# Seven of 416 gather slots of a graph layer fetched row by row by the queues of SP and ACT

### What does this kernel compute?

```python
def _L2_gnn_ref(feats_n, edges, weight):
    hs, ts = (edges[0], edges[1])
    n = feats_n.shape[0]
    deg = jax.ops.segment_sum(jnp.ones_like(hs, dtype=feats_n.dtype), hs, num_segments=n)
    sqrt_d_inv = deg ** (-0.5)
    scaled = sqrt_d_inv[:, None] * feats_n
    agg = jax.ops.segment_sum(scaled[ts], hs, num_segments=n)
    msg = sqrt_d_inv[:, None] * agg
    out = msg @ weight.T
    return jax.nn.relu(out)
```

### Which lines change?

In groups 12, 24, 36 and 48 of the third layer SP's queue, and in groups 18, 30 and 42 ACT's queue, fetches the eighth slot in place of POOL. The slot's 128 indices are copied to one partition, loaded into registers in sixteens, and each row is a DMA of its own with a register address. Each queue has two slot buffers; slot i waits until the group of slot i-2 is summed. TensorE waits for the rows of such a group on a semaphore of its own.

```diff
+        BY_ROW = [range(12, NG, 12), range(18, NG, 12)]
+        row_regs = [[eng.alloc_register(f"row{q}_{k}") for k in range(16)] for q, eng in enumerate((nc.sync, nc.scalar))]
+        ROWI = A2[0:1, 0:2048].bitcast(I32)
...
+            s_ix = [sem(f"{tag}_ix{q}") for q in range(2)]
+            s_byrow = [[sem(f"{tag}_byrow{q}{k}") for k in range(2)] for q in range(2)]
+            row_b = [[A2[:, 2048 + 256 * q + 128 * k:2176 + 256 * q + 128 * k] for k in range(2)] for q in range(2)]
...
+            def rows_one_by_one(eng, q):
+
+                groups = BY_ROW[q]
+                at = 1024 * q
+                for i, n in enumerate(groups):
+                    s = n * G + G - 1
+                    eng.dma_start(ROWI[0:1, at + i * P:at + (i + 1) * P], idx[:, s:s + 1]).then_inc(s_ix[q], 16)
+                eng.wait_ge(s_ix[q], 16 * len(groups))
+                for i, n in enumerate(groups):
+                    if i >= 2:
+                        eng.wait_ge(s_sum, groups[i - 2] + 1)
+                    for p0 in range(0, P, 16):
+                        eng.load(row_regs[q], ROWI[0:1, at + i * P + p0:at + i * P + p0 + 16])
+                        for k in range(16):
+                            r = eng.snap(row_regs[q][k], min_val=0, max_val=NP - 1)
+                            eng.dma_start(row_b[q][i % 2][p0 + k:p0 + k + 1, :], table[ds(r, 1), :]).then_inc(s_byrow[q][i % 2], 16)
...
-                        for k in range(G):
+                        for k in range(G - 1 if by_row(n) else G):
...
+                if not l1:
+                    @block.sync
+                    def _(sp):
+                        rows_one_by_one(sp, 0)
+
+                    @block.scalar
+                    def _(a):
+                        rows_one_by_one(a, 1)
...
-                        pe.wait_ge(s_rows[n % 4], 16 * G * (n // 4 + 1))
+                        pe.wait_ge(s_rows[n % 4], 16 * taken(n))
+                        rows = [rows_b[n % 4][:, k, :] for k in range(G)]
+                        if by_row(n):
+                            q, i = by_row(n)
+                            pe.wait_ge(s_byrow[q][i % 2], 16 * P * (i // 2 + 1))
+                            rows[G - 1] = row_b[q][i % 2]
```

More of the change, by code:

```diff
@@ L1335, in gather_sum, with by_row, taken @@
             s_sa, s_so = sem(f"{tag}_sa"), sem(f"{tag}_so")
+            s_ix = [sem(f"{tag}_ix{q}") for q in range(2)]
+            s_byrow = [[sem(f"{tag}_byrow{q}{k}") for k in range(2)] for q in range(2)]
+            row_b = [[A2[:, 2048 + 256 * q + 128 * k:2176 + 256 * q + 128 * k] for k in range(2)] for q in range(2)]
+            def by_row(n):
+                if not l1:
+                    for q, groups in enumerate(BY_ROW):
+                        if n in groups:
+                            return q, groups.index(n)
+                return None
+            def taken(n):
+                return sum(G - 1 if by_row(k) else G for k in range(n % 4, n + 1, 4))
+            def rows_one_by_one(eng, q):
[13 more added lines that the diff above has]
+                            eng.dma_start(row_b[q][i % 2][p0 + k:p0 + k + 1, :], table[ds(r, 1), :]).then_inc(s_byrow[q][i % 2], 16)
             mid_b = [A2[:, 7000 + 208 * k:7208 + 208 * k].bitcast(F16) for k in range(KL1)]
@@ L1381, in _ @@
                         pe.wait_ge(s_oh, n + 1)
-                        pe.wait_ge(s_rows[n % 4], 16 * G * (n // 4 + 1))
+                        pe.wait_ge(s_rows[n % 4], 16 * taken(n))
[4 more added lines that the diff above has]
+                            rows[G - 1] = row_b[q][i % 2]
                         for k in range(G):
-                            last = pe.matmul(psf[:, ds(tiles[k], P)], oh_b[n % 2][:, k * P:(k + 1) * P], rows_b[n % 4][:, k, :],
+                            last = pe.matmul(psf[:, ds(tiles[k], P)], oh_b[n % 2][:, k * P:(k + 1) * P], rows[k],
                                              start=False, stop=False, skip_group_check=True)
```

### What does the profiler show before the change?

One profiled execution on the slowest core, in us unless ns is written; L12 is line 12 of the kernel. 1 busy time (PEld: TensorE's weight loads), 2 busy tenths in 40 slices (PEclk: granted clock), 3 DMA queues, 4 the chain that ended last, 5 costly groups with the idle time before them and its releaser, 6 DMA issues. The chain is left out here.

```text
span 3292.8 us, 37389 instructions
## 1 busy us (share of the span) xinstructions
PE 1730.2 (53%) x9926; PEld 1430.6 (43%) x9926; DVE 1978.4 (60%) x5423; ACT 1575.5 (48%) x3077; POOL 2081.3 (63%) x2164
## 2 busy tenths in 40 slices
PE   1255665756556666643333335365565554556554
PEld 1244654645434444423333333354554433445443
DVE  5767678867677777741111114367667655766765
ACT  0144755743379888820000001376676515667663
POOL 3567777770067777747777771677777327777770
PEclk9656767767788888876565657687787776777776
DMA  3532333332232222211122113444454234444440
GB/s 90 105 82 67 85 79 76 83 74 72 76 85 53 53 53 53 53 50 53 52 53 53 53 52 40 142 134 129 128 138 127 57 93 130 130 127 137 128 127 28
DMA packets 176426, 279.98 MB, mean 85 GB/s; under 512 B 52488, under 2 KB 105985, under 8 KB 176231
## 3 DMA queue, kind: packets, MB, share of 16 engines
q0 software_dynamic: 82992, 199.20, 23.6%
q1 hardware_dynamic: 92400, 76.80, 8.7%
q10 hardware_dynamic: 838, 1.60, 0.2%
HBM read 253.05 MB, written 25.20 MB: 84 GB/s over the span
## 5 line engine op out<-in xcount | busy, mean ns | idle before, releaser
L1351 POOL DMA_INDIRECT A<-tab,A x832 | 789.4, 949 | 457.9 <-issue 253.0
L1559 POOL DMA_INDIRECT A<-tab,i x832 | 792.9, 953 | 428.1 <-issue 250.7
L1384 PE MATMUL ps<-A 128*128 128x128 f32 x1664 | 348.3, 394 | 515.8 <-DMA A<-tab,A 511.2
L726 POOL DMA_INDIRECT A<-tab,A x465 | 474.3, 1020 | 191.7 <-issue 140.8
L1384 PEld LDWEIGHTS ps<-A 128*128 128x128 f32 x1664 | 321.3, 296 | 551.8 <-issue 551.8
L1406 DVE TENSOR_SCALAR A<-iota_row,A 128x128 f32<-128x128 f32 x416 | 89.9, 306 | 432.0 <-PE ps L1384 419.2
L1648 PE MATMUL ps<-A 128*128 128x132 f32 x1664 | 267.6, 326 | 147.7 <-ACT A L1596 138.7
L1648 PEld LDWEIGHTS ps<-A 128*128 128x128 f32 x1664 | 246.8, 231 | 191.1 <-issue 190.7
L1630 PE MATMUL ps<-A 128*128 x1664 | 268.2, 328 | 54.3 <-ACT A L1579 52.8
L1630 PEld LDWEIGHTS ps<-A 128*128 128x128 f32 x1664 | 252.4, 240 | 65.4 <-issue 62.2
L493 ACT ACTIVATE SM<-SM 128x25 f32<-128x25 f32 x3 | 0.7, 225 | 566.7 <-DVEq L414 566.7
(11 more groups left out here) (419 smaller groups left out, 3658.3 us busy)
## 6 DMA issues: line engine op xcount, KB each, us to landing
A<-dl_dram SPq DMA_DIRECT2D x104, 256.0 KB
A<-tab,A POOLq DMA_INDIRECT x1297, 2.5
hid<-dl_dram SPq DMA_DIRECT2D x59, 256.0 KB, 3.4
A<-tab,i POOLq DMA_INDIRECT x832, 2.8
tab<-A SPq DMA_DIRECT2D x5, 768.0 KB, 7.4
A<-tab SPq DMA_DIRECT2D x9, 384.0 KB, 6.3
tab<-A SPq DMA_DIRECT2D x2, 1536.0 KB, 5.9
tab<-A SPq DMA_DIRECT2D x5, 512.0 KB, 6.6
```

Of the source, the lines that this page charges most:

```text
L726: g.indirect_dma_start(out=ring_b[n % NR0][:, k, 0:WA0], out_offset=None, in_=tab0, in_offset=bass.IndirectOffsetOnAxis(ap=i0[:, s:s + 1], ...
L1351: g.indirect_dma_start(out=rows_b[n % 4][:, k, :], out_offset=None, in_=table, in_offset=bass.IndirectOffsetOnAxis(ap=idx[:, s:s + 1], axis=0)
L1384: last = pe.matmul(psf[:, ds(tiles[k], P)], oh_b[n % 2][:, k * P:(k + 1) * P], rows_b[n % 4][:, k, :], start=False, stop=False, skip_group ...
L1559: g.indirect_dma_start(out=rows_b[n % NROW][:, k, :], out_offset=None, in_=tab3, in_offset=bass.IndirectOffsetOnAxis(ap=i3[:, s:s + 1], ax ...
```

### How fast was the old version?

| | us |
|---|---|
| time, median of 3 | 3305.16 |
| lowest and highest | 3296.59, 3306.45 |
| the profiled execution's own time | 3294.66 |
| its span | 3292.8 |
| POOL busy in the span | 2081.3 (63%) |
| gathers of L1351, both layers: busy | 789.4 (832 instructions) |
| TensorE products of L1384, both layers: busy | 348.3 (1664 instructions) |

### Did it help?

About level: a run takes 0.28% less time than it did.

The kernel takes 3291.13 us after the change (median of 10 runs, 3282.63 to 3295.8), against 3298.56 us for the kernel before in the 10 runs that stand beside them. The ratio is 0.9972, 95% interval 0.9961 to 0.9983: 0.28% faster, or 9.2 us of 3298.56 (5.6 to 12.9 us by the interval).

The account below looks back on a forecast made before the run. The prediction took POOL's queue of gathers to bound the third layer: 7 x 1.25 = 8.7 us saved, less small losses, a net 6 to 9 us of 3305 us, gives about 3297 us, range 3284 to 3314 us.

Parts of the forecast that it names:

- What bounds the stage: Third layer: POOL's queue of gathers sets the pace; TensorE waits 331.0 us in all, POOL waits for nobody.
- The gross gain: Third layer: seven of 416 gathers leave POOL, one every 1.25 us, so the stage ends 8.7 us earlier.
- The cost of a row: SP's and ACT's queues, third layer: a row takes 0.5 to 0.8 us against 0.94 us available, so both keep up.
- The way to the slower side: SP's queue: a row costs say 1.1 us, buffers stop POOL, about 3375 us; slower by over 0.3% given 0.22.
- What the rows take back: Third layer's gathers: tiny transfers on the same DMA engines may make each gather some ns longer.
- The semaphores cleared at two barriers: At two barriers: the additional semaphores are cleared there, counted among the little expected to be lost; no separate size.
- The predicted time: Whole kernel: about 3297 us from 3305 us, 0.25% faster; within 0.3% given 0.45, faster by over 0.3% given 0.33.

### Why was the prediction right, and where it missed?

The main cause of the measured 9.2 us (5.6 to 12.9) is the seven gathers that POOL no longer issues: in the third layer POOL's queue sets the pace, and each gather holds it for 1.25 us (0.94 us of work and a gap of 0.30 us). With thirteen gathers taken away the kernel took 18.1 us less (13.8 to 22.4), with thirteen slots fetched by row as well but all 416 gathered it took as long as before (ratio 0.9996, 0.9986 to 1.0007).

- **What bounds the stage.** The prediction said that TensorE waits for POOL and POOL for nobody. It held: in the trace after the change POOL has only its 0.3 us gaps, and TensorE's wait before a group with a slot by row is shorter by 1.23 us, one gather. The first-to-last start of the gathers fell from 519.9 to 512.3 us.
- **The gross gain, 7 x 1.25 = 8.7 us.** The stage became 7.6 us shorter in the trace after the change, and 9.0 us shorter when the row fetches were left out altogether. With them left out the kernel took 11.5 us less (7.3 to 15.8), which the intervals do not tell apart from the 9.2 us.
- **The cost of a row, put at 0.5 to 0.8 us.** It was 0.50 us on SP's queue, the low end of the estimate, against the 0.94 us that the schedule gives. The prediction took it from four stores of 0.32 us and loads of 0.43 us, which it called small though each moves 64 KB, and allowed for registers on top; the row's own DMA instruction takes 0.225 us, shorter than those stores. The way to the slower side, rows dearer than 0.94 us, was therefore far off: TensorE's waits before the seven groups sum to 36.3 us with the rows and to 36.2 us with the rows left out, and even with thirteen slots, some 68 us for 128 rows, the waits before these groups were as short (5.15 us). The price that the prediction gave to that way, about 3375 us, is not the sum of its own terms, 3305 - 8.7 + 85 = 3381 us before anything that TensorE makes up afterwards; no run has rows that late.
- **What the rows take back.** The prediction expected each gather to become some ns longer. In the trace after the change the pitch, the time from one gather's start to the next, went from 1.253 to 1.256 us, which over 408 pitches is 1.2 us. But with the rows left out it was 1.254 us, a third of this rise without any row; with all slots gathered and the 896 rows fetched unread it was 1.254 us and the time that of before (ratio 1.0004, 0.9995 to 1.0012), and with 1664 unread rows it was again 1.254 us. A cost above 4 us for the change's rows is excluded, and above 2.3 us for the 1664; the last 1.2 us may be one execution's scatter. This term was named on too little: a lengthening caused by the rows is not shown.
- **The semaphores cleared at two barriers.** The barriers stand behind the second layer and behind the third. VectorE is idle there, ahead of its next instruction, for 1.14 and 0.94 us before the change, 1.18 and 0.98 us after it with six more semaphores in each layer, and 1.21 and 1.01 us with ten more. The term is some 0.1 us and was rightly taken as small.
- **The predicted time.** This is the step that was off: 3297 us is 8 us below 3305.16 us, the median of the three runs at hand. Ten runs put the kernel before at 3298.56 us, so the time measured after is 3291.13 us, 6 us lower than forecast, while the difference, 0.28% against 0.25%, was met. Three runs that lie 10 us apart were too weak a base for an absolute time with an effect of 9 us. The range of 3284 to 3314 us would have held an unchanged kernel too, so the time alone says little for the mechanism. That the gain came out within 0.3% rather than above is in part luck: the interval, 0.17% to 0.39%, lies on both sides of that bound.

The Trainium skill, page "DMA: Bandwidth & Descriptors", section "Issuing engines are not separate DMA queues", says that DMAs started by different engines end up on the same 16 DMA engines and that starting them from several saves only the starting engine's time. The runs agree on the saving: what was saved is POOL's time of issue, 1.25 us a gather, and that was worth having because it was the bound. On which engines the rows ran is not shown here.

### What carries over to other kernels?

Where one queue's issue time sets the pace and not the transfers, count what a request costs that queue and move requests to idle queues, even by a far dearer route: 128 rows cost SP 64 us and spare POOL 1.25 us, and that still pays as long as the 64 us fit between two uses. Check the fit in the waits: a moved slot that comes in time makes its group's wait shorter by just one request, a late one makes it longer. Doubling the dose and fetching without using tell gain from cost more sharply than the change alone when the effect is 0.3% and runs scatter as much.

### What did the runs show of the hardware that was not expected?

A row with a register address held ACT's queue 213 ns and SP's 224 ns at least, medians 214 and 225; the longest took 463 and 348 ns. The 512 B of a row go as one packet. The packets of one stretch of 45 us (1700 to 1745 us), first in the kernel before, then in the kernel after:

```profile
DMA packets 1144, 2.37 MB, mean 53 GB/s; under 512 B 568, under 2 KB 568, under 8 KB 1143
```

```profile
DMA packets 1348, 2.45 MB, mean 54 GB/s; under 512 B 672, under 2 KB 768, under 8 KB 1344
...
q10 hardware_dynamic: 128, 0.03, 0.3%
...
q1 hardware_dynamic: 64, 0.02, 0.2%
...
A<-tab ACTq DMA_DIRECT2D x64, 0.5 KB
```

ACT issued 64 rows, and its queue shows 128 packets, two for each row; SP's queue shows 64. Of these 192 packets 96 have from 512 B to under 2 KB (768 - 672), a size that no packet had before (568 - 568), so the other packet of a row is a smaller one.

The Trainium skill, page "DMA: Bandwidth & Descriptors", section "Why a DMA increments its semaphore by 16 and not by 1", says that for a DMA from SP or ACT only the engines in use post a +1 each, and the issuing queue writes the rest of the 16 itself. The trace agrees so far as two packets, one of data and one small, are what one engine in use would leave; who wrote the other 15 is shown by no run here.

The end of the stage is slow in every trace: in each of the six kernels measured the last group starts 12.8 to 13.8 us after the one before it, where 10 us is the rule, and in the kernel after the last two start 12.34 and 13.75 us after the one before them. The DMA engines show more busy time there and move less: 0.62 of the time and 31 GB/s from 1974 to 2000 us, 0.19 and 52 GB/s in the 100 us ahead. The timeline of the kernel after:

```profile
1981.34 3.78 PE L1434 MATMUL ps<-A 128*128 128x128 f32 x16 [8.58 <-DMA A<-tab,A]
...
1986.43 0.95 POOL L1387 DMA_INDIRECT A<-tab,A  x1 [0.30 <-issue]
1995.09 3.49 PEld L1434 LDWEIGHTS ps<-A 128*128 128x128 f32 x16 [10.26 <-issue]
1995.09 3.78 PE L1434 MATMUL ps<-A 128*128 128x128 f32 x16 [9.97 <-DMA A<-tab,A]
```

Between the last gather's start and the last group 8.7 us pass, as before the change (1992.86 to 2001.53). The slow end has no part in the result, and its cause was not tried.
